# Convolved attention in a fused block: the scores of the first heads are moved ahead of the second batch's queries, keys and values, and PSUM banks are dealt out by use

## The chip, the cores and the metric

One core of a Trainium2 chip runs one program. The metric is device microseconds, the median of three runs. "PE" is TensorE, "DVE" VectorE, "ACT" ScalarE, "POOL" GpSimd and "SP" SyncE; "PEld" are TensorE's weight loads.

## The reference

A residual block of four parts runs on x of 32 sequences, 256 tokens each, 256 features, all in float32: cross attention to a context of 77 tokens, two layers of local attention with a gated feed-forward, a causal attention whose scores are convolved, and a gated channel mix. The change lies in the third part:

```python
x = x + _L0_xattn_ref(_layernorm(x), ctx, ctx, mask, ...)
x = x + _L0_ffn_ref(_layernorm(x), ...)              # two layers
x = x + _L1_xattn_ref(_layernorm(x), ctx, ...)       # the part that changes
x = x + _L1_ffn_ref(_layernorm(x), ...)

# _L1_xattn_ref, H = 16 heads of width 16, T = 256
q, k, v = heads(x @ Wq), heads(x @ Wk), heads(x @ Wv)
attn0 = where(mask, 0.0, q @ k.T * scale).reshape(1, B * H, T, T)
attn = conv_general_dilated(attn0, kernels, padding=1, feature_group_count=B * H)   # 3x3, one kernel per batch and head
attn = where(mask, -inf, attn)
out = (softmax(attn) @ v) @ proj_W + proj_b
```

The kernels of the convolution come from the context and are made once, ahead of the main loop.

## The kernel before

The main loop makes 16 passes, each with two sequences ("batches" 0 and 1) of two token tiles of 128. Every engine has its program written out by hand in the order in which it runs; semaphores tie them together. Nothing reorders it.

**Banks.** PSUM has eight banks. TensorE's program calls `take(key, read)` for each result: it picks the next bank of a ring, has TensorE wait for the semaphore that says the bank's last result has been read, and notes the new reader. Ring 0 holds banks 0 to 5, dealt in turn to nearly everything; ring 1 holds banks 6 and 7.

**The convolved attention, opening.** For each batch DVE adds the feed-forward's result, takes mean and variance (L1140 to L1148), POOL raises the variance to the power -0.5 (`scale`, L1502), and DVE normalises (L1155). TensorE transposes the normalised tokens (`to_features`, L453), ACT and DVE copy the halves out (L823, L1179), and TensorE multiplies with Wq and Wk (L481), one bank for each half of the features, both batches in it. Then come the values of all four tiles (L470). DVE moves queries and keys to SBUF (L1371, L1376), ACT the values (L929). Only then come the first four heads' scores (L709).

**The heads.** 32 heads (two batches of 16, table `CONV`) run through a pipeline of one loop over u, with `AHEAD` = 4. Each fp32 matmul leaves two records in the trace. For every even u TensorE makes scores of heads u+4 and u+5 (L709, key "s3"); for every u the convolution of head u+1 as products of POOL's four differences of the scores ("S4") with band matrices fetched by DMA, into two banks (L724: "c3m" for the middle, "c3o" for the outer ones, which the far mask of L728 closes); the transposes of head u-1's probabilities (L735, "t3"); and for every even u the product of heads u-4 and u-3 with the values (L749, "z3"). DVE masks the scores (`kept_scores`, L1402), adds the halves of the middle products (L1413, semaphore pq_ready), and joins them with the outer ones while it takes the minimum (L1423, e3_ready). ACT brings the third product over (`second_product`, L943 and L944), takes exponentials (L834, p3_ready) and copies the transposes back (`turned`, L842, pt3_ready); in its loop it does this in that order. POOL makes S4 (L1546, L1547).

**Work of the first batch inside the loop.** When batch 0's heads are done (u from 20), its outputs are turned to tokens (`heads_to_tokens`, L697, "zk"), divided by the sums (DVE L1186, L1188, `tokens_out`), transposed (`to_features` 7), projected (L470, "p3"), added to x (DVE L1386, `add_conv`, semaphore x3_ready), normalised again (moments, POOL's power, `normalised`) and transposed (`to_features` 8). All these take banks of ring 0, between those of the heads. Batch 1 has the same after the loop, and the channel mix follows.

Of the kernel before, what the change touches and what calls it, by code (L numbers as in the profile page):

```python
# [11 lines left out]
ALU = mybir.AluOpType  # L12
# [3 lines left out]
P = 128  # L16
B, T, D = 32, 256, 256
KD = D // P
# [24 lines left out]
RING = 6  # L43
# [26 lines left out]
def bass_cross_local_conv_mix_kernel(nc, a, out):  # L70

    with ExitStack() as ctx:
# [294 lines left out]
        def _(pe):  # L367
# [58 lines left out]
            with pe.Fori(0, ITERS) as it:  # L426
                turn, readers = [0, 0], {}
# [16 lines left out]
                def to_features(n, src, bb):  # L444

                    for m in range(KD):
                        b = take(("fT", n, m, bb), ((feat_a, feat_v)[m], feat_at(n, bb)))
# [13 lines left out]
                def to_tokens(key, reader, w, n=D, shift=False, src=None, col=0):  # L461

                    t = key[-1]
                    b = take(key, reader)
# [213 lines left out]
                for bb in range(NB):  # L678
                    to_features(6, xn, bb)
                    features_in(6, bb)  # L680
                    for m in range(KD):
                        to_columns(("q3", m), (qk3_ready, m), W["L1_xattn_Wq"], m, seq, part=bb)
                    for m in range(KD):
                        to_columns(("k3", m), (qk3_ready, KD + m), W["L1_xattn_Wk"], m, seq, part=bb)
                for t in range(NT):
                    to_tokens(("v3", t), (v3_ready, t), W["L1_xattn_Wv"])
                pe.wait_ge(qk3_ready, due(qk3_ready, it, 2 * KD - 1))
                pe.wait_ge(v3_ready, due(v3_ready, it, NT - 1))
                pe.wait_ge(ones3_ready, due(ones3_ready, it, 0))
                def heads_to_tokens(bb):  # L690

                    for i2 in range(2):
                        b = take(("zk", bb, i2), (tok_ready, tok_at(7, 2 * bb + i2)))
# [6 lines left out]
                for u in range(-AHEAD, len(CONV) + 3):  # L700
                    if u % 2 == 0 and u + AHEAD < len(CONV):

                        pair = [(u + AHEAD + i, CONV[u + AHEAD + i][1], take(("s3", u + AHEAD + i), (s0_ready, u + AHEAD + i))) for i in range(2)]
                        bb = CONV[u + AHEAD][0]
                        for jt in range(2):
                            for n, h, b in pair:
# [5 lines left out]
                                if jt == 1:  # L712
                                    last.then_inc(full_of(("s3", n)), 1)
# [993 lines left out]
```

## Time and profile before

| | |
|---|---|
| median of 3 runs | 7328.47 us (7327.27 to 7329.04) |
| profiled execution: its own time | 7323.5 us |
| its span, first to last instruction | 7321.6 us |
| mean granted clock of TensorE | 0.936 of full speed |
| TensorE matmuls busy | 6422.9 us |

The profiled execution is a single one, 5.0 us below the median. Times in the timelines are microseconds from the span's start. The second pass, of which most rows are, has its convolved attention from about 1003 to 1155; the passes follow each other every 438.7 us (the stores of the output stand at 737.7 and, fifteen passes later, at 7318.2).

### The profile page before, as it was taken

Reading aid. Unit: us, or ns where it says so; the run is one execution under the profiler, and the core shown is the slowest. Engines: PE = TensorE matmul, PEld = TensorE weight load, DVE = VectorE, ACT = ScalarE, POOL = GpSimd, SP = SyncE. Lnnn points to the kernel's source line nnn. Section 1 sums busy time; section 2 is a strip of 40 time slices with the busy share of each in tenths; the row PEclk is TensorE's granted clock in tenths of the full one; section 3 lists DMA queues with packets and bytes.
Section 4 is the critical chain, followed back from the end, with each engine's and each line's share of the span. In section 5 each row is a group of like instructions: output and inputs, shape, how many; then the busy total and the mean of one; then the engine's idle time right before and its main releaser. Section 6 shows DMA issues by size and latency. Waiting matters only on the chain.

```text
span 7321.6 us, 118379 instructions
## 1 busy us (share of the span) xinstructions
PE 6422.9 (88%) x38174; PEld 4994.1 (68%) x38430; DVE 4154.9 (57%) x11007; ACT 3187.2 (44%) x8480; POOL 2243.8 (31%) x2723
## 2 busy tenths in 40 slices
PE   6699898988989899898989989898898989989898
PEld 3477676766767677676766767677676766767677
DVE  4455556556555555556556555555656556555555
ACT  1244445344353444445354344444445354353444
POOL 0124233142323324233142423314232242423314
PEclk7799999999999999999999999999999999999999
DMA  3001010010100101010010101101010010101101
GB/s 109 7 7 43 7 37 19 7 49 1 48 7 24 31 7 43 7 39 17 8 47 1 49 7 26 30 7 46 4 39 17 9 46 1 49 7 26 30 7 45
DMA packets 313108, 184.20 MB, mean 25 GB/s; under 512 B 15252, under 2 KB 310164, under 8 KB 312468
## 3 DMA queue, kind: packets, MB, share of 16 engines
q1 hardware_dynamic: 312468, 176.08, 9.2%
q8 instruction: 351, 5.75, 0.3%
q14 instruction: 289, 2.37, 0.1%
HBM read 165.52 MB, written 10.52 MB: 24 GB/s over the span
## 4 chain that ended last, share of the span: by engine, by line
PE 40%; issue 39%; DVE 10%; POOL 7%; ACT 3%; POOLq 0%; DVEq 0%; ACTq 0%; DMA 0%; SPq 0%; another core or an unknown queue 0%
PE bank L724 11%; PE bank L470 4%; PE bank L481 4%; PE bank L709 3%; POOL e_cols L1511 2%; PE bank L735 2%; PE bank L673 2%; PE bank L749 2%; DVE h_cols L1282 2%; PE bank L645 2%; PE bank L592 2%; PE bank L624 1%; DVE ss L1269 1%; DVE o_cols L1291 1%; POOL o_cols L1546 1%
## 5 line engine op out<-in xcount | busy, mean ns | idle before, releaser
L724 PEld LDWEIGHTS bank<-qk_cols,o_cols 128*128 128x128 f32 x8192 | 1016.5, 202 | 250.4 <-issue 171.5
L724 PE MATMUL bank<-qk_cols,o_cols 128*128 128x129 f32 x8192 | 1108.8, 291 | 78.9 <-ACT e_cols L842 44.0
L834 ACT ACTIVATE e_cols<-e_cols,mx 128x256 f32<-128x256 f32 (+1 forms) x2048 | 859.3, 477 | 239.9 <-DVE mx L1196 227.8
L1502 POOL TENSOR_TENSOR rstd<-rstd,half 128x2 f32<-128x2 f32 x160 | 112.2, 701 | 2474.2 <-DVE rstd L1148 2474.2
L1546 POOL TENSOR_TENSOR o_cols<-h_cols 128x256 f32<-128x256 f32 x1024 | 614.5, 622 | 695.3 <-DVE h_cols L1402 618.6
L1413 DVE TENSOR_TENSOR e_cols<-bank,third 128x512 f32<-128x512 f32 x512 | 354.1, 692 | 808.2 <-ACT third L944 807.9
L1526 POOL TENSOR_TENSOR h_cols<-h_cols,rotl 128x256 f32<-128x256 f32 x512 | 545.4, 1085 | 801.0 <-DVE h_cols L1282 801.0
L470 PE MATMUL bank<-w_qkv,F 128*128 128x512 f32 x1536 | 685.2, 596 | 36.9 <-DVE h_cols L1282 25.8
L943 ACT COPY third<-bank 128x256 f32<-128x256 f32 x512 | 190.5, 372 | 1130.2 <-PE bank L724 1129.9
L481 PE MATMUL bank<-F,w_w 128*128 128x256 f32 x2816 | 621.0, 379 | 23.4 <-DVE F L1181 23.4
L842 ACT COPY e_cols<-bank 128x512 f32<-128x512 f32 (+1 forms) x1024 | 588.8, 577 | 112.7 <-PE bank L631 107.0
L481 PEld LDWEIGHTS bank<-F,w_w 128*128 128x128 f32 x2816 | 527.4, 189 | 102.3 <-ACT F L825 30.0
L1547 POOL TENSOR_TENSOR o_cols<-h_cols 128x512 f32<-128x512 f32 x512 | 574.7, 1122 | 0.0
L470 PEld LDWEIGHTS bank<-w_qkv,F 128*128 128x128 f32 x1536 | 283.3, 190 | 374.2 <-issue 290.8
L1196 DVE TENSOR_REDUCE mx<-e_cols 128x4 f32<-128x308 f32 (+2 forms) x640 | 384.8, 601 | 22.0
L836 ACT ACTIVATE e_cols<-e_cols,mx 128x77 f32<-128x77 f32 x1024 | 354.1, 348 | 93.4 <-DVE mx L1196 92.4
L1423 DVE CUSTOM_DVE_ANT_0 e_cols<-e_cols,bank 128x256 f32<-128x256 f32 x1024 | 388.3, 416 | 7.7 <-DVE e_cols L1413 7.7
L645 PE MATMUL bank<-V,e_cols 128*128 128x65 f32 x3072 | 392.0, 271 | 0.0
L1402 DVE TENSOR_TENSOR h_cols<-bank,keepT 128x512 f32<-128x512 f32 x512 | 329.9, 682 | 91.5 <-PE bank L709 48.8
L645 PEld LDWEIGHTS bank<-V,e_cols 128*128 128x128 f32 x3072 | 376.7, 193 | 2.4
L735 PE MATMUL bank<-w_ident,e_cols 128*128 128x128 f32 x2048 | 316.2, 278 | 51.1 <-DVE x L1386 38.9
L1345 DVE SCALAR_TENSOR_TENSOR h_cols<-bank,w_b,h_cols 128x512 f32<-128x512 f32 x192 | 144.0, 750 | 375.5 <-PE bank L481 321.6
(233 smaller groups left out, 11702.3 us busy)
## 6 DMA issues: line engine op xcount, KB each, us to landing
qk_cols<-tap_rows SPq DMA_DIRECT2D x512, 260.0 KB, 3.3
xin<-in_x SPq DMA_DIRECT2D x17, 512.0 KB, 3.5
out<-y SPq DMA_DIRECT2D x16, 512.0 KB
w_qkv<-in_L_ffn_wqkv SPq DMA_DIRECT2D x2, 1536.0 KB, 9.3
w_w<-in_w1p SPq DMA_DIRECT2D x2, 1408.0 KB, 13.3
ctxT<-in_ctxT SPq DMA_DIRECT2D x16, 154.0 KB, 3.2
tap_rows<-F SPq DMA_DIRECT2D x4, 514.0 KB, 7.2
w_w<-in_w2p SPq DMA_DIRECT2D x2, 768.0 KB, 12.7
```

The costliest lines, as they stand in the source:

```text
L470: last = mm(b[:, 0:n], lhs, w[:, k, col:col + n], start=k == 0, stop=k == KD - 1)
L481: last = mm(b[:, bb * T:(bb + 1) * T], w[:, k, m * P:(m + 1) * P], rhs(k, bb), start=k == 0, stop=k == KD - 1)
L645: last = mm(zs[h // 4][:, (h % 4) * (HD2 + 1):(h % 4 + 1) * (HD2 + 1)], PT[:, (u - 1) % PR, blk * P:(blk + 1) * P], V2[:, kt, h, :], start ...
L724: last = mm(b[:, lo:lo + P + 1], S4[:, (u + 1) % DR, n, jt, :], band[:, (u + 1) % BR, n, jt:jt + P + 1][:, ::-1], start=j == 0 and jt == 0 ...
L735: last = tp(b[:, (jt * 2 + i2) * P:(jt * 2 + i2 + 1) * P], E[:, (u - 1) % ER, i2 * T + jt * P:i2 * T + (jt + 1) * P], ident[:])
L834: last = f(e, e, ACT.Exp, bias=mx[:, u % ER, g:g + 1], scale=sign)
L842: copy(PT[0:rows, u % PR, :], bank_of(key)[0:rows, :]).then_inc(probs_turned, 1)
L1196: v.tensor_reduce(m, e, AX_X, ALU.max, negate=True).then_inc(ready, 1)
L1423: last = v.tensor_tensor_reduce(e[:, i, :], e[:, i, :], bank_of(("c3o", n))[:, i * T:(i + 1) * T], 1.0, HUGE, ALU.add, ALU.min, mx[:, n % ...
L1526: last = g.tensor_tensor(b4[:, :, lo:lo + HD2 // 2], q4[:, :, hi:hi + HD2 // 2], wide(rotl[:, l, t % 2, 2 * i + 1, lo:lo + HD2 // 2], [P, ...
L1546: g.tensor_tensor(S4[:, u % DR, n], after, middle, op)
L1547: last = g.tensor_tensor(S4[:, u % DR, 0:4:3].rearrange("p e j q -> p j q e"), s[:, :, 0:T].rearrange("p j (q e) -> p j q e", e=2), s[:, : ...
```

## The change

**Rings by use.** There are six rings over the same eight banks. In the convolved attention the scores have banks 0 and 1 (ring 2), the two results of the convolution share banks 2, 3 and 4 (ring 3), the transposes have bank 5 alone (ring 4), the heads' outputs 6 and 7 (ring 1), now taken singly, the second only when it is needed. The opening's second batch takes 2 to 5 (ring 5). The first batch's work inside the loop takes its banks from ring 3; after the loop ring 0 is used as before.

**Opening.** Queries and keys are made by batch: one bank for both halves of a batch's queries, one for its keys. Batch 0's queries, keys and values and the scores of heads 0 and 1 stand ahead of batch 1's queries and keys; heads 2 and 3 ahead of batch 1's values. On DVE three memsets move to the front, and the moving of queries and keys to SBUF goes by batch, between the normalisations and the first masks.

**Loop.** ACT copies the transposes of head u-2 at the head of its turn. DVE's and ACT's parts of batch 0's work are moved by one or two turns. POOL's power for the next pass's first norm moves from head 11 to head 14; that of batch 0's last norm from head 28 to behind head 31.

```diff
-RING = 6
+RINGS = ((0, 1, 2, 3, 4, 5), (6, 7), (0, 1), (2, 3, 4), (5,), (2, 3, 4, 5))
@@ TensorE
-                    b = turn[0] % RING if ring == 0 else RING + turn[1] % (8 - RING)
+                    b = RINGS[ring][turn[ring] % len(RINGS[ring])]
-                for bb in range(NB):
-                    to_features(6, xn, bb)
+                def queries_keys(bb):
+                    to_features(6, xn, bb, ring=5 * bb)
                     features_in(6, bb)
-                    ...
+                    for i, name in enumerate(("q", "k")):
+                        key = (name + "3", bb)
+                        b = take(key, (qk3_ready, 2 * bb + i), ring=5 * bb)
+                        for m in range(KD):
+                            for k in range(KD):
+                                last = mm(b[:, m * T:(m + 1) * T], W["L1_xattn_W" + name][:, k, m * P:(m + 1) * P], seq(k, bb), start=k == 0, stop=k == KD - 1)
+                        last.then_inc(full_of(key), 1)
+                def values(bb):
+                    for t in (2 * bb, 2 * bb + 1):
+                        to_tokens(("v3", t), (v3_ready, t), W["L1_xattn_Wv"], ring=5 * bb)
+                def scores(first):
+                    bb = CONV[first][0]
+                    if first % H == 0:
+                        pe.wait_ge(qk3_ready, due(qk3_ready, it, 2 * bb + 1))
+                    for jt in range(2):
+                        for n in (first, first + 1):
+                            b = take(("s3", n), (s0_ready, n), ring=2) if jt == 0 else bank_of(("s3", n))
+                            ...
+                queries_keys(0)
+                values(0)
+                scores(0)
+                queries_keys(1)
+                scores(2)
+                values(1)
-                for u in range(-AHEAD, len(CONV) + 3):
-                    if u % 2 == 0 and u + AHEAD < len(CONV):
+                for u in range(-1, len(CONV) + 3):
+                    if u >= 0 and u % 2 == 0 and u + AHEAD < len(CONV):
+                        scores(u + AHEAD)
-                            b = take((w, u + 1), (read, u + 1))
+                            b = take((w, u + 1), (read, u + 1), ring=3)
-                        b = take(("t3", u - 1), (pt3_ready, u - 1))
+                        b = take(("t3", u - 1), (pt3_ready, u - 1), ring=4)
-                            zs = [take(("z3", bb, hf), (zt_ready, 2 * bb + hf), ring=1) for hf in range(2)]
+                            zs = {}
+                        if at % 8 == 0:
+                            zs[at // 8] = take(("z3", bb, at // 8), (zt_ready, 2 * bb + at // 8), ring=1)
-                        heads_to_tokens(0)
+                        heads_to_tokens(0, ring=3)       # to_features(7), to_features(8) and p3 alike
@@ ACT
+                    if u >= 2:
+                        turned(u - 2, ("t3", u - 2), P, pt3_ready)
                     if u + 1 < len(CONV):
                         second_product(u + 1)
                     if u < len(CONV):
                         exponentials(u, u, 2, T, e3_ready, p3_ready, sign=-1.0)
-                    if u >= 2:
-                        turned(u - 2, ("t3", u - 2), P, pt3_ready)
-                    if u == H + 7:
+                    if u == H + 6:
                         features(7, 0)
-                    if u == H + 16:
+                    if u == H + 14:
                         features(8, 0)
@@ DVE
+                queries_keys(0)
+                features(6, 1)
+                kept_scores(0)
+                kept_scores(1)
+                queries_keys(1)
+                kept_scores(2)
+                kept_scores(3)
-                    if u == H + 7:
+                    if u == H + 6:
                         features(7, 0)
-                    if u == H + 10:
+                    if u == H + 9:
                         add_conv(0)
                         moments(5, 0, halves_of(x))
-                    if u == H + 5:
+                    if u == H + 4:
                         tokens_out(0)
@@ POOL
-                    if u == H // 2 + 3:
+                    if u == H // 2 + 6:
                         pool.wait_ge(x0_var, due(x0_var, it + 1, 0))
-                    if u == H + 12:
-                        scale(5, 0)
+                scale(5, 0)
                 scale(5, 1)
```

Three places in the engines' order follow. The first is TensorE's opening, from batch 0's queries (Wq) on; L709, in the changed kernel L705, are scores, and a row stands for so many equal instructions. Before:

```order
L481 MATMUL bank<-F,w_L_xattn_Wq 128x256 x4
L481 MATMUL bank<-F,w_L_xattn_Wk 128x256 x4
L452 REGISTER_ALU
L453 MATMUL bank<-w_ident,xn 128x128
L452 REGISTER_ALU
L453 MATMUL bank<-w_ident,xn 128x128 x3
L458 REGISTER_ALU
L481 MATMUL bank<-F,w_L_xattn_Wq 128x256 x4
L481 MATMUL bank<-F,w_L_xattn_Wk 128x256 x4
L470 MATMUL bank<-w_L_xattn_Wv,F 128x256 x8
L709 MATMUL bank<-h_cols,qk_cols 128x256 x8
```

Now, from the same place:

```order
L687 MATMUL bank<-F,w_L_xattn_Wq 128x256 x4
L687 MATMUL bank<-F,w_L_xattn_Wk 128x256 x4
L470 MATMUL bank<-w_L_xattn_Wv,F 128x256 x4
L705 MATMUL bank<-h_cols,qk_cols 128x256 x4
L452 REGISTER_ALU
L453 MATMUL bank<-w_ident,xn 128x128
L452 REGISTER_ALU
L453 MATMUL bank<-w_ident,xn 128x128 x3
L458 REGISTER_ALU
L687 MATMUL bank<-F,w_L_xattn_Wq 128x256 x4
L687 MATMUL bank<-F,w_L_xattn_Wk 128x256 x4
```

Half the values and the first pair's scores now stand ahead of batch 1's transposes; the second pair and the other values follow the last row shown.

The second place is TensorE inside the loop at u = 25, where batch 0's projection (L470, "p3") is worked in; each bank's number is kept, and behind it stand the semaphores that TensorE waits for. Before, from the second tile's projection to the transposes of head 25:

```order
L470 MATMUL bank1<-w_L1_xattn_proj_W,F 128x256 [waits e3_ready]
L470 MATMUL bank1<-w_L1_xattn_proj_W,F 128x256
L709 MATMUL bank2<-h_cols,qk_cols 128x256 [waits pq_ready,pt3_ready]
L709 MATMUL bank3<-h_cols,qk_cols 128x256
L709 MATMUL bank2<-h_cols,qk_cols 128x256
L709 MATMUL bank3<-h_cols,qk_cols 128x256
L724 MATMUL bank4<-qk_cols,o_cols 128x129 [waits e3_ready,s4_ready,band_in3]
L724 MATMUL bank4<-qk_cols,o_cols 128x129 x3
L724 MATMUL bank5<-qk_cols,o_cols 128x129 [waits pt3_ready]
L724 MATMUL bank5<-qk_cols,o_cols 128x129 x3
L728 MATMUL bank5<-far_m,ident_b 128x512
L735 MATMUL bank0<-w_ident,e_cols 128x128 [waits p3_ready,x3_ready]
```

Now, the same stretch:

```order
L705 MATMUL bank0<-h_cols,qk_cols 128x256 [waits s0_ready]
L435 REGISTER_ALU
L705 MATMUL bank1<-h_cols,qk_cols 128x256 [waits s0_ready]
L705 MATMUL bank0<-h_cols,qk_cols 128x256
L705 MATMUL bank1<-h_cols,qk_cols 128x256
L740 MATMUL bank2<-qk_cols,o_cols 128x129 [waits e3_ready,s4_ready,band_in3]
L740 MATMUL bank2<-qk_cols,o_cols 128x129 x3
L740 MATMUL bank3<-qk_cols,o_cols 128x129 [waits x3_ready]
L740 MATMUL bank3<-qk_cols,o_cols 128x129 x3
L744 MATMUL bank3<-far_m,ident_b 128x512
L751 MATMUL bank5<-w_ident,e_cols 128x128 [waits p3_ready,pt3_ready]
```

The outer products of head 27, which waited for ACT's copy of the transposes, now wait for DVE's reading of the projection (x3_ready); the transposes, which waited for that reading, now wait for their own last copy.

The third place is ACT at the end of the loop: L842 (now L862) is `turned`, L834 (now L854) an exponential, L823 (now L843) batch 0's `features(8, 0)`. Before, from the copy of head 28's transposes on:

```order
L842 COPY e_cols<-bank3 128x512 [waits bank_full3]
L830 REGISTER_ALU
L834 ACTIVATE e_cols<-e_cols,mx 128x256 [waits e3_ready]
L834 ACTIVATE e_cols<-e_cols,mx 128x256
L841 REGISTER_ALU
L842 COPY e_cols<-bank0 128x512 [waits bank_full0]
L841 REGISTER_ALU
L842 COPY e_cols<-bank3 128x512 [waits bank_full3]
L823 COPY F<-bank1 128x256 [waits bank_full1]
L842 COPY e_cols<-bank4 128x512 [waits bank_full4]
```

Now, from the exponentials of head 30 on:

```order
L854 ACTIVATE e_cols<-e_cols,mx 128x256 [waits e3_ready]
L854 ACTIVATE e_cols<-e_cols,mx 128x256
L840 REGISTER_ALU
L843 COPY F<-bank3 128x256 [waits bank_full3]
L861 REGISTER_ALU
L862 COPY e_cols<-bank5 128x512 [waits bank_full5]
L850 REGISTER_ALU
L854 ACTIVATE e_cols<-e_cols,mx 128x256 [waits e3_ready]
L854 ACTIVATE e_cols<-e_cols,mx 128x256
L861 REGISTER_ALU
L862 COPY e_cols<-bank5 128x512 [waits bank_full5]
```

The feature copy stands ahead of the last exponentials and of three copies of transposes, and those three copies share bank 5.

## Rows read from the trace of the kernel before

**Rows 1.** Page, part 1: busy time, share and instructions of each engine.

```profile
PE 6422.9 (88%) x38174; PEld 4994.1 (68%) x38430; DVE 4154.9 (57%) x11007; ACT 3187.2 (44%) x8480; POOL 2243.8 (31%) x2723
```

**Rows 2.** Groups of TensorE's matmuls by shape; last the idle time before them.

```profile
L724 PE MATMUL bank<-qk_cols,o_cols 128*128 128x129 f32 x8192 | 1108.8, 291 | 78.9 <-ACT e_cols L842 44.0 <-POOL o_cols L1547 34.9
...
L735 PE MATMUL bank<-w_ident,e_cols 128*128 128x128 f32 x2048 | 316.2, 278 | 51.1 <-DVE x L1386 38.9 <-issue 0.7
...
L709 PE MATMUL bank<-h_cols,qk_cols 32*128 32x256 f32 x2048 | 295.0, 409 | 52.2 <-DVE xn L1188 26.3 <-ACT F L823 13.1 <-issue 12.1
```

**Rows 3.** Busy time by stretch, second pass: PE, PEld, DVE, ACT, POOL, clock.

```profile
1060.00:1101.00 41.00, 40.68 (x323) 32.26 (x327) 25.86 (x84) 22.86 (x59) 27.67 (x37) 1.00 0.29 73
...
1022.00:1024.00 2.00, 2.00 (x9) 2.00 (x10) 0.59 (x1) 0.00 (x0) 2.00 (x4) 0.50 0.00 0
```

**Rows 4.** Timeline of the stage's opening, second pass (start, us, engine, ...).

```profile
1004.62 1.97 PE L481 MATMUL bank<-F,w_L_xattn_Wq 128*128 128x256 f32 x8 [0.56 <-ACT F L823]
...
1008.14 0.74 DVE L1155 TENSOR_SCALAR xn<-x,mv,rstd 128x256 f32<-128x256 f32 x2 [0.81 <-POOL rstd L1502]
...
1012.96 2.73 DVE L1376 TENSOR_SCALAR qk_cols<-bank,w_parity 128x512 f32<-128x512 f32 x4 [0.17 <-PE bank L481]
...
1013.62 3.62 PE L470 MATMUL bank<-w_L_xattn_Wv,F 128*128 128x256 f32 x16
...
1015.72 0.11 DVE L1381 MEMSET h_cols<- 128x64 f32 x1
...
1017.74 2.00 PE L709 MATMUL bank<-h_cols,qk_cols 32*128 32x256 f32 x16 [0.51 <-issue]
...
1021.92 3.40 PE L724 MATMUL bank<-qk_cols,o_cols 128*128 128x129 f32 x16 [2.18 <-POOL o_cols L1547]
...
1031.16 1.13 PE L709 MATMUL bank<-h_cols,qk_cols 32*128 32x256 f32 x8
```

**Rows 5.** Timeline of two undisturbed heads, second pass.

```profile
1082.01 1.13 PE L709 MATMUL bank<-h_cols,qk_cols 32*128 32x256 f32 x8
...
1083.07 2.05 PE L724 MATMUL bank<-qk_cols,o_cols 128*128 128x129 f32 x16
...
1085.17 0.60 PE L735 MATMUL bank<-w_ident,e_cols 128*128 128x128 f32 x4
...
1085.70 1.04 PE L749 MATMUL bank<-e_cols,h_cols 128*17 128x256 f32 x8
...
1086.68 2.05 PE L724 MATMUL bank<-qk_cols,o_cols 128*128 128x129 f32 x16
...
1087.17 0.42 DVE L1423 CUSTOM_DVE_ANT_0 e_cols<-e_cols,bank 128x256 f32<-128x256 f32 x1
```

**Rows 6.** Timeline where the first batch's end is worked in, second pass.

```profile
1101.29 1.09 PE L697 MATMUL bank<-w_ident,y 128*128 128x128 f32 x8
...
1122.27 1.89 PE L470 MATMUL bank<-w_L_xattn_proj_W,F 128*128 128x256 f32 x8
...
1128.44 1.16 PE L724 MATMUL bank<-qk_cols,o_cols 128*128 128x129 f32 x8 [2.12 <-ACT e_cols L842]
...
1132.03 1.11 PE L735 MATMUL bank<-w_ident,e_cols 128*128 128x128 f32 x4 [2.43 <-DVE x L1386]
...
1144.67 1.95 PE L724 MATMUL bank<-qk_cols,o_cols 128*128 128x129 f32 x16
```

**Rows 7.** Timeline of the last heads, second pass.

```profile
1146.38 0.91 ACT L834 ACTIVATE e_cols<-e_cols,mx 128x256 f32<-128x256 f32 x2
...
1148.18 0.66 PE L453 MATMUL bank<-w_ident,xn 128*128 128x128 f32 x4
...
1149.82 2.11 PE L749 MATMUL bank<-e_cols,h_cols 128*17 128x256 f32 x16
...
1149.96 0.38 ACT L823 COPY F<-bank 128x256 f32<-128x256 f32 x1
...
1150.22 0.60 ACT L842 COPY e_cols<-bank 128x512 f32<-128x512 f32 x1
```

More of the change, by code:

```diff
@@ L426, in _ @@
             with pe.Fori(0, ITERS) as it:
-                turn, readers = [0, 0], {}
+                turn, readers = [0] * len(RINGS), {}
                 def take(key, read, ring=0):
-                    b = turn[0] % RING if ring == 0 else RING + turn[1] % (8 - RING)
+                    b = RINGS[ring][turn[ring] % len(RINGS[ring])]
                     turn[ring] += 1
@@ L459, in features_in, with to_tokens @@
                     pe.wait_ge(feat_v, due(feat_v, it, feat_at(n, bb)))
-                def to_tokens(key, reader, w, n=D, shift=False, src=None, col=0):
+                def to_tokens(key, reader, w, n=D, shift=False, src=None, col=0, ring=0):
                     t = key[-1]
-                    b = take(key, reader)
+                    b = take(key, reader, ring)
                     for k in range(KD):
@@ L698, in heads_to_tokens @@
                         last.then_inc(full_of(("zk", bb, i2)), 1)
-                for u in range(-AHEAD, len(CONV) + 3):
-                    if u % 2 == 0 and u + AHEAD < len(CONV):
[L703 to L706, printed above, removed]
-                                r = (h // 2) % 4
-                                rows = slice(32 * r, 32 * r + 32)
-                                last = mm(b[:, jt * T:(jt + 1) * T],
-                                          KT3[rows, h // 8, h % 2, bb * T + jt * P:bb * T + (jt + 1) * P],
-                                          QT[rows, h // 8, bb * T:(bb + 1) * T], start=True, stop=True)
-                                if jt == 1:
-                                    last.then_inc(full_of(("s3", n)), 1)
+                for u in range(-1, len(CONV) + 3):
+                    if u >= 0 and u % 2 == 0 and u + AHEAD < len(CONV):
+                        scores(u + AHEAD)
                     if 0 <= u + 1 < len(CONV):
@@ L922, in _ @@
                     f(G[0:HR, HF % 2, :], b[64:64 + HR, :], ACT.Gelu, bias=W[f"b1{l}"][64:64 + HR, 2 * HF:2 * HF + 1]).then_inc(g_ready, 1)
-                features(6, 0)
-                features(6, 1)
-                ahead(ACT.Exp)
-                for t in range(NT):
-                    act.wait_ge(full_of(("v3", t)), full_at(("v3", t), it))
-                    b = bank_of(("v3", t))
-                    copy(V3[:, t, :, 0:HD], b[:, 0:D].rearrange("p (h d) -> p h d", h=H)).then_inc(v3_ready, 1)
+                for bb in range(NB):
+                    features(6, bb)
+                    if bb == 0:
+                        ahead(ACT.Exp)
+                    for t in (2 * bb, 2 * bb + 1):
+                        act.wait_ge(full_of(("v3", t)), full_at(("v3", t), it))
+                        b = bank_of(("v3", t))
+                        copy(V3[:, t, :, 0:HD], b[:, 0:D].rearrange("p (h d) -> p h d", h=H)).then_inc(v3_ready, 1)
                 def heads_out(n):
```

80 lines of the change are left out of this document (41 added, 39 removed).

## Prediction

> **What bounds the kernel now.** I read the page's busy shares first, then the groups of TensorE's matmuls with the idle time before them, then the busy time by stretch, and last the timeline of one pass at the places where that idle time falls. TensorE is busy for 88% of the span [rows 1]; the others are far below. In the middle of the convolved attention it is busy 40.68 of 41 us, with POOL at 27.67, DVE at 25.86 and ACT at 22.86 [rows 3]: there nothing but less TensorE work would help, and the change removes none. So a gain can only come from where TensorE stands still. The idle time before the stage's matmuls, divided by 16 passes, is one wait each: before the convolution 2.18 us for POOL's differences and 2.75 for ACT's copy of the transposes, before the transposes 2.43 for DVE's add into x, before the scores 1.64 for DVE's division and 0.82 for ACT's feature copy [rows 2]. The 2.18 us is the opening's [rows 4]; the 2.75 are 2.12 beside the projection [rows 6] and 0.63 that is left; the others lie where batch 0's end is worked in.
>
> Idling costs a second time. After the opening's wait the convolution's 16 records took 3.40 us [rows 4] where they take 2.05 [rows 5], and the granted clock was 0.50 of full speed, the 1.2 GHz level, in those two microseconds [rows 3]. After the 2.43 us wait the transposes took 1.11 us [rows 6] against 0.60 [rows 5].
>
> **Price list.** From one start to the next in two undisturbed heads [rows 5]: a pair's scores 1.06 us (1082.01 to 1083.07), one head's convolution 2.10, transposes 0.53, a pair's heads' outputs 0.98. The two heads take 2 x 2.10 + 2 x 0.53 + 1.06 + 0.98 = 7.30. A group of eight records of Wq, Wk or values is 1.81, half of the 3.62 for sixteen [rows 4].
>
> **The opening.** Before, from batch 0's first Wq record at 1004.62 to the scores of the fourth pair at 1031.16 are 26.5 us [rows 4]. Now I lay the new order out from the same start. Batch 0's queries, keys and values: 3 x 1.81, to 1010.05. The first scores need DVE's three evacuations of batch 0, which stand behind batch 1's normalisation. That ended at 1008.88 [rows 4]; the three memsets ahead of it are at most 0.11 each [rows 4], so 1009.2. Four evacuations took 2.73, so three take 2.05, with some 0.1 for the signal: 1011.3. TensorE stands for 1.2 us. Scores to 1012.4; four transposes 0.66 [rows 7] and their copy to SBUF about 0.5 (0.38 [rows 7] and the signals) to 1013.5; queries and keys to 1017.1; scores of heads 2 and 3 to 1018.2; values to 1020.0. DVE has masked heads 0 and 1 between 1013.5 and 1015 and POOL has had over 4 us for the first differences, so the 2.18 us wait finds its work done. Then convolution 2.10, scores 1.06, two convolutions, transposes 0.53: 1027.9. That is 3.3 us before 1031.16. The 0.63 left of ACT's copy came from the ring in which the convolution's bank followed the transposes' bank; they now have separate rings, so it goes too. Opening: 3.9 us per pass. Ends: 4.5 if the 1.2 us stand shrinks to half, 2.5 if the clock falls there (3.40 - 2.05 = 1.35 more).
>
> **Batch 0's end inside the loop.** Before, from the first head's tokens at 1101.29 to the end of the last convolution (1144.67 + 2.10) are 45.5 us [rows 6]. The work in it at the prices above: ten convolutions 21.0, nine transposes 4.8, three pairs of scores 3.2, four pairs of outputs 3.9, the tokens 1.09 and the projection 1.89 [rows 6], one set of feature transposes 0.66 [rows 7]: 36.5. What waits remain? Each inserted result takes a bank of the ring of three, so the next convolution's first bank is the one that DVE joined last. In an even turn DVE ends that 2.42 us after the convolution (1087.17 + 0.42 against 1085.17 [rows 5]), say 2.5 with the signal; TensorE comes back to it after transposes, outputs and the insertion: 0.53 + 0.98 + 1.09 = 2.60 for the tokens, no wait, and 0.53 + 0.98 + 0.66 = 2.17 for the features, 0.35. The projection's bank is wanted by head 27's outer products: after the last tile DVE needs one add and the signal, some 0.6, and TensorE has scores and four middle records, 2.1, first. ACT's copy and DVE's division come a turn earlier and have as much. So 36.9 instead of 45.5: 8.6 us per pass, of which 7.0 are the waits and the rest the slow records behind them. Ends: 9.0 with no wait at all; 5.8 if one wait of the present kind stays (2.12 [rows 6] and some clock).
>
> **The last heads.** This is the part that pays. ACT now stops at `features(8, 0)` before it copies head 29's transposes, and the transposes of heads 29, 30 and 31 share one bank. With T = 1146.8 for the end of the last convolution: the feature transposes begin at 1148.18, T + 1.4 [rows 7]; ACT copies at T + 1.9 to 2.3 and only then head 29's transposes, to 2.9 (0.60 [rows 7]). TensorE transposes head 30, to 3.5; ACT takes head 31's exponentials (0.91 [rows 7]) to 3.8 and copies head 30 to 4.4; TensorE transposes head 31 to 5.0, then the outputs of heads 28 and 29 to 6.0, and of 30 and 31 to 7.0. Before, these ended at 1149.82 + 2.11, T + 5.2 [rows 7]. Loss 1.8 us, and all that follows hangs on those outputs. Ends: 0 (if ACT gets to the feature copy without waiting) and 3.3 (if the stands make the clock fall, 1.35 to 1.5 more).
>
> **The rest.** POOL's two powers move behind heads that it has time for: where the first now stands POOL is busy 27.67 of 41 us and TensorE loses nothing [rows 3], so 0; uncovered it would be one small POOL instruction. ACT's copy at the head of its turn fills the time in which ACT waits for the middle product: 0. SP sends the same band transfers on the same events. The count of instructions is the same but for registers.
>
> **Sum.** 3.9 + 8.6 - 1.8 = 10.7 us per pass, 171 over 16. The profiled execution took 7323.5, so 7152; the median of the runs is 5.0 above it: 7157.
>
> **Rivals.**
>
> *The clock falls once more, or one wait stays.* The opening's 1.2 us and the last heads' two stands are new. Against it: the falls that the rows show came behind 2.18 and 2.43 us. It takes 2 to 3.5 us per pass off the gain: 7190 to 7213. 19%.
>
> *The last heads cost nothing,* and the waits inside the loop vanish altogether: up to 13.5 per pass, 7112; I give 7112 to 7130. 10%.
>
> *The waits only move.* The inserted work still shares banks with the convolution, now among three instead of six, so the same readers could hold the same banks as long: 7328. Against it are the margins of 1.5 us above, and that each reader now comes a turn earlier. 4%.
>
> *One bank for the transposes is too few: slower.* Its place is every head: transposes of head n wait for ACT's copy of head n-1. They follow each other every 3.65 us (7.30 / 2), so the copy has 3.1 us; it needs 0.60, and ACT's work is 22.86 us of 41 [rows 3], so it should wait for TensorE, not the reverse. If it is late by more than 10.7 / 32 = 0.33 us a head, the gain is gone; if the copy lay bare (0.60 and 0.1 for the signal, less nothing), 0.7 x 32 x 16 = 358 us make it 7515. The same would hold for the three banks of the convolution, whose reader ends 2.5 us after a convolution while the bank is wanted at 0.53 + 0.98 + 2.10 + 0.53 + 1.06 = 5.2. 5%, with ends from 7343 on.
>
> The Trainium skill speaks for this rival: its page "Perfetto Trace Analysis" (Matmul Optimizations) wants all eight banks at work for as much parallelism as there is, and (Matmuls) independent groups to rotate through banks so that one's evacuation lies beside the next one's matmuls. By that rule a kind with a single bank would run bare, and the time would be the 7515 just worked out. The rows speak against it so far, since between two groups of transposes other kinds fill 3.1 us, and the stretch in rows 3 cannot show a single bank because there is none in it.
>
> **How the numbers follow.** Forecast 7157, 60%, its own range 7130 to 7185 (1.7 us per pass to either side). The 2% left lie between 7213 and 7328. From 7112 to 7213 I have 60 + 19 + 10 = 89%; the ends lie at the bounds of the costs, and leave out the old kernel's time and anything slower. 0.2% is 15 us, about what a measurement of this kernel can tell from no change. Faster 0.91, same 0.04, slower 0.05.
>
> **What would show it.** In the profile after: idle time before the convolution's matmuls on POOL and on ACT's copy near 0; before the transposes nothing on DVE's add into x, but some 0.8 us per pass on ACT's copy, at the last two heads; before the scores about 1.2 us per pass on DVE's evacuation of the keys; the opening from first Wq to fourth pair near 23 us; from the tokens to the last convolution near 37; clock 1.00 in both stretches. What would make me wrong: an idle time before the transposes or the convolution that comes with every head, or a granted clock of 0.50 in the opening or after the last heads.

## The result, and the profile after

The changed kernel takes 7107.92 us (median, 7103.28 to 7110.73), the kernel before beside it 7327.87: 0.9703 of it, 95% interval 0.9686 to 0.9719. The profiled execution fell from 7323.5 to 7110.7, by 212.8 us or 13.3 per pass. Forecast were 10.7 per pass and 7157. The time lies 22 us below the forecast's own range (7130 to 7185) and 4 us below 7112, the low end of all that was held likely.

The page's busy times and the groups of TensorE's matmuls with the idle time before them, after, answer to [rows 1, 2]:

```profile
PE 6362.3 (89%) x38430; PEld 4932.2 (69%) x38430; DVE 4155.8 (58%) x11007; ACT 3235.8 (46%) x8480; POOL 2252.5 (32%) x2723
```

```profile
L740 PE MATMUL bank<-qk_cols,o_cols 128*128 128x129 f32 x8192 | 1041.7, 280 | 6.6 <-DVE mx L1452 6.5
...
L751 PE MATMUL bank<-w_ident,e_cols 128*128 128x128 f32 x2048 | 309.0, 273 | 22.5 <-ACT e_cols L862 22.5
L705 PE MATMUL bank<-h_cols,qk_cols 32*128 32x256 f32 x2048 | 289.9, 400 | 14.0 <-DVE qk_cols L1394 14.0
```

Before the convolution (now L740) 78.9 us became 6.6, before the transposes (L751) 51.1 became 22.5, before the scores (L705) 52.2 became 14.0. And 60.6 us less of TensorE's busy time are the same matmuls at a higher clock: the convolution's took 1108.8, now 1041.7. (The trace of before has 256 records fewer, so it is a little more than that.)

The opening after, second pass, in the timeline:

```profile
989.48 1.97 PE L687 MATMUL bank<-F,w_L_xattn_Wq 128*128 128x256 f32 x8 [0.56 <-ACT F L843]
...
995.77 1.13 PE L705 MATMUL bank<-h_cols,qk_cols 32*128 32x256 f32 x8 [0.87 <-DVE qk_cols L1394]
...
1004.57 1.95 PE L740 MATMUL bank<-qk_cols,o_cols 128*128 128x129 f32 x16
...
1012.36 1.13 PE L705 MATMUL bank<-h_cols,qk_cols 32*128 32x256 f32 x8
```

The first convolution has no wait and no slow record; one wait of 0.87 us for DVE's keys is new. From the first Wq to the fourth pair are 22.88 us, where [rows 4] has 26.54. In the end of batch 0 one short wait is left, before head 24's convolution:

```profile
1081.63 1.09 PE L724 MATMUL bank<-w_ident,y 128*128 128x128 f32 x8
...
1091.06 2.02 PE L740 MATMUL bank<-qk_cols,o_cols 128*128 128x129 f32 x16 [0.40 <-DVE mx L1452]
...
1115.97 1.95 PE L740 MATMUL bank<-qk_cols,o_cols 128*128 128x129 f32 x16
```

From the tokens to the start of the last convolution are 34.34 us against 43.38 [rows 6]. The last heads have the two stands, each on ACT's copy of the transposes. The first copy is late because the feature copy (the row at 1119.95) came ahead of it; the second stand is that of two heads' transposes back to back on one bank, which run e3 keeps without the first and run e5, with two banks, loses:

```profile
1119.48 0.66 PE L453 MATMUL bank<-w_ident,xn 128*128 128x128 f32 x4
1120.86 0.66 PE L751 MATMUL bank<-w_ident,e_cols 128*128 128x128 f32 x4 [0.73 <-ACT e_cols L862]
1122.20 0.66 PE L751 MATMUL bank<-w_ident,e_cols 128*128 128x128 f32 x4 [0.68 <-ACT e_cols L862]
1122.78 1.79 PE L769 MATMUL bank<-e_cols,h_cols 128*17 128x256 f32 x16
...
1119.95 0.37 ACT L843 COPY F<-bank 128x256 f32<-128x256 f32 x1 [1.36 <-PE bank L453]
1120.22 0.59 ACT L862 COPY e_cols<-bank 128x512 f32<-128x512 f32 x1
```

**Pass by pass.** One pass does not show where 2.6 us more than forecast come from, so I took the same six stretches in every pass, between the starts and ends of the matmul groups named (means over the first 15 passes, us; the same stretches for each run below):

| stretch | before | after | e1 | e2 | e3 |
|---|---|---|---|---|---|
| early stages: context's keys to the second feed-forward's end | 262.10 | 261.94 | 261.64 | 261.30 | 261.92 |
| opening: to the fourth pair's scores | 29.29 | 24.34 | 24.33 | 29.95 | 24.11 |
| steady heads: to the first head's tokens | 70.13 | 69.27 | 70.14 | 69.27 | 69.27 |
| batch 0's end: to the end of the last convolution | 45.67 | 36.29 | 45.72 | 36.26 | 36.29 |
| last heads: to the end of the outputs | 5.30 | 6.65 | 5.30 | 6.65 | 5.70 |
| behind: to the next pass | 26.34 | 27.29 | 26.17 | 26.94 | 26.31 |

Before and after differ by 4.95 + 0.86 + 9.38 - 1.35 - 0.95 + 0.16 = 13.05 us per pass, 209 of the 213. The opening is not the same in all passes. Three of before, then two of after, in the view by stretch (length, busy TensorE, granted clock, where 1.00 is 2.4 GHz and 0.50 is 1.2; what lies between is a mix of the two):

```profile
1003.62:1031.16 27.54, 23.24 (x135) 0.94 0.07 17
1440.53:1471.30 30.77, 26.25 (x136) 0.83 0.06 15
2315.05:2343.87 28.82, 24.30 (x135) 0.88 0.07 17
```

```profile
988.48:1012.36 23.88, 21.88 (x135) 1.00 0.08 20
1412.52:1438.09 25.57, 23.57 (x135) 0.93 0.07 18
```

Before, five passes have the 27.5 us of the first row, three some 28.8 and eight 30.8; idle time is nearly the same in all (4.3 to 4.5 us in these rows), the clock is not. The forecast was read from the pass of the first row, one of the cheapest. After, eleven have 23.9 and five 25.6.

### The profile page after: what moved, and what is told of

It reads as the page before. It is cut to its first block, busy times and chain, and to the rows that moved or that the text cites. A ratio compares the mean times of both kernels' runs of the same rounds, so it can differ in the third digit from the quotient of the medians.

```text
span 7108.9 us, 120267 instructions
## 1 busy us (share of the span) xinstructions
PE 6362.3 (89%) x38430; PEld 4932.2 (69%) x38430; DVE 4155.8 (58%) x11007; ACT 3235.8 (46%) x8480; POOL 2252.5 (32%) x2723
## 4 chain that ended last, share of the span: by engine, by line
PE 45%; issue 35%; DVE 11%; POOL 6%; ACT 3%; POOLq 0%; DVEq 0%; ACTq 0%; SPq 0%; DMA 0%
PE bank L740 12%; PE bank L470 5%; PE bank L481 4%; PE bank L705 4%; POOL e_cols L1541 2%; PE bank L751 2%; PE bank L673 2%; PE bank L769 2%; DVE h_cols L1303 2%; PE bank L645 2%; PE bank L592 2%; PE bank L624 2%; DVE ss L1290 1%; DVE o_cols L1312 1%; PE bank L744 1%
## 5 line engine op out<-in xcount | busy, mean ns | idle before, releaser
L740 PEld LDWEIGHTS bank<-qk_cols,o_cols 128*128 128x128 f32 x8192 | 955.5, 191 | 163.8 <-issue 162.1
L740 PE MATMUL bank<-qk_cols,o_cols 128*128 128x129 f32 x8192 | 1041.7, 280 | 6.6 <-DVE mx L1452 6.5
L854 ACT ACTIVATE e_cols<-e_cols,mx 128x256 f32<-128x256 f32 (+1 forms) x2048 | 860.4, 478 | 241.0 <-DVE mx L1217 227.8
L470 PE MATMUL bank<-w_qkv,F 128*128 128x512 f32 x1536 | 685.4, 596 | 37.3 <-DVE h_cols L1303 26.3
L862 ACT COPY e_cols<-bank 128x512 f32<-128x512 f32 (+1 forms) x1024 | 593.7, 580 | 133.4 <-PE bank L631 106.9
L470 PEld LDWEIGHTS bank<-w_qkv,F 128*128 128x128 f32 x1536 | 283.9, 191 | 375.2 <-issue 290.9
L843 ACT COPY F<-bank 128x256 f32<-128x256 f32 x224 | 82.7, 369 | 563.4 <-PE bank L453 556.6
L673 PE MATMUL bank<-w_w,h_cols 128*128 128x256 f32 x1536 | 336.7, 379 | 0.0
```

The lines of the kernel that those rows point to most:

```text
L470: last = mm(b[:, 0:n], lhs, w[:, k, col:col + n], start=k == 0, stop=k == KD - 1)
L673: last = mm(b[:, 0:D], HH[:, k, t * P:(t + 1) * P], W[f"w2{l}"][:, k, :], start=k == 0, stop=k == HF)
L740: last = mm(b[:, lo:lo + P + 1], S4[:, (u + 1) % DR, n, jt, :], band[:, (u + 1) % BR, n, jt:jt + P + 1][:, ::-1], start=j == 0 and jt == 0 ...
L854: last = f(e, e, ACT.Exp, bias=mx[:, u % ER, g:g + 1], scale=sign)
L862: copy(PT[0:rows, u % PR, :], bank_of(key)[0:rows, :]).then_inc(probs_turned, 1)
```

## The experiments

Each was timed beside the kernel before, whose median was 7302 to 7317 on these chips; in brackets stand the share of it and its 95% interval. Two changed kernels are compared by their times (7107.92 above, 7103.53 in e11 on another chip) or by stretches.

**e1 and e2, the two halves.** e1 has the new opening and the loop of before (one ring for all but the outputs, the old turns on DVE, ACT and POOL):

```diff
-RINGS = ((0, 1, 2, 3, 4, 5), (6, 7), (0, 1), (2, 3, 4), (5,), (2, 3, 4, 5))
+RINGS = ((0, 1, 2, 3, 4, 5), (6, 7))
```

> The new opening alone; in the loop the one ring of six banks, the old turns of DVE, ACT and POOL. Theory (the 2.5 us per pass by which the gain went past the forecast are mostly clock: the row of before from which the opening was sized is a pass with the fewest slow microseconds): the opening gains 5.0 us per pass, 29.3 to 24.3 as the means over the passes of both traces say, so 7328 - 79 = 7249. Rival (the surplus comes from the loop): the opening gains the 3.3 of the forecast, 7275.

Measured 7231.52 (0.9878, 0.9863 to 0.9893), 83 us less than before: the theory. e2 has the opening of before (features, queries and keys of both batches, then all values) and the new loop:

```diff
-                queries_keys(0)
-                values(0)
-                scores(0)
-                queries_keys(1)
-                scores(2)
-                values(1)
+...
+                scores(0)
+                scores(2)
```

> The opening of before, with the banks by use, the earlier insertions and ACT's and POOL's new order in the loop. Theory: 0.9 before the tokens and 9.4 behind them gained, 1.35 lost at the last heads and 1.0 behind them in the slower clock, 7.9 us per pass, so 7201. Rival (the surplus comes from the loop): 9.9 per pass or more, 7170 or below. If the two halves need each other, the gains of the two runs fall short of 213 in sum.

Measured 7182.28 (0.9816, 0.9802 to 0.9829), 132 us less, nearest to the theory's 126. The gains add up: 216, against 214 (e11) and 220 for the whole change. The table shows each half where it should be, the other stretches nearly as before (e2's opening is 0.66 longer). The surplus over the forecast sits mostly in the opening.

**e3, the last heads.** ACT's feature copy back behind head 30's copied transposes:

```diff
-                    if u == H + 14:
+                    if u == H + 16:
                         features(8, 0)
```

> The changed kernel with ACT's feature copy of the next stage back behind head 30's copied transposes. Theory: the first of the two stands of TensorE at the last heads (0.73 us) goes, the second (0.68, one bank, transposes back to back) stays; with what the clock gives back behind it 0.7 to 1.7 us per pass, 7081 to 7097. Rival: the next stage waits for the late feature copy as long as is saved: 7108.

Measured 7073.58 (0.9665, 0.9652 to 0.9678), 30 to 34 us below the changed kernel's two medians (7103.53 in e11, 7107.92), 2.0 per pass, a little more than expected. Its timeline keeps one of the two stands:

```profile
1115.96 0.66 PE L453 MATMUL bank<-w_ident,xn 128*128 128x128 f32 x4
1116.45 0.60 PE L751 MATMUL bank<-w_ident,e_cols 128*128 128x128 f32 x4
1117.73 0.66 PE L751 MATMUL bank<-w_ident,e_cols 128*128 128x128 f32 x4 [0.68 <-ACT e_cols L862]
```

0.95 us of it lie in the last heads and 0.98 in the stretch behind, which nothing in the edit shortens. After the change the clock there was lower, as the same stretch before and after (second pass) shows:

```profile
1151.92:1178.09 26.17, 17.03 (x73) 0.93 0.07 22
```

```profile
1124.57:1152.05 27.48, 18.55 (x73) 0.83 0.07 22
```

So much is shown: the two stands cost 1.35 where they are, and the stretch behind is 0.95 longer on the mean, by slow records. That these follow from the stands is not shown. The last heads take 6.65 in every pass after, but the stretch behind falls into two groups: 27.4 to 27.9 (18.6 busy) in eleven passes, and 25.9 to 26.4 (16.9 busy), as before, in the four others that are followed by a pass. These four have the slow opening of 25.6, so a pass has one of the two slow stretches, not both. The third pass after:

```profile
1550.30:1576.73 26.43, 16.86 (x74) 0.93 0.07 23
```

And e5 below, which has no stand at the last heads, has the slow stretch behind them in eight of fifteen passes; e3, with one stand, has it in three. The third pass of e5, the last heads and the stretch behind:

```profile
1544.62:1549.75 5.13, 5.13 (x42) 1.00 0.00 0
1549.75:1577.74 27.99, 18.64 (x74) 0.88 0.06 21
```

What sets the clock there stays open.

**e4, ACT's order.** The turned copy last in ACT's turn, as before the change, the single bank kept:

```diff
-                    if u >= 2:
-                        turned(u - 2, ("t3", u - 2), P, pt3_ready)
                     if u + 1 < len(CONV):
                         second_product(u + 1)
                     ...
+                    if u >= 2:
+                        turned(u - 2, ("t3", u - 2), P, pt3_ready)
```

> The changed kernel with ACT's old order inside a turn: the copy of the transposes behind the middle product and the exponentials, with one bank for the transposes. Theory (the one bank is enough only because the copy stands first in its turn): transposes wait for the copy at every head; bank to bank the loop is transposes 0.53, outputs or scores 1.0, half a convolution 1.0, the two middle copies 0.6, exponentials 0.9, the copy 0.6 and signals, some 4.8 us against 3.6, so 1.2 us x 32 heads x 16 passes, 610 us and some clock: 7700 to 7900. Rival (ACT has time, its order is worth nothing): 7108.

Measured 7653.28 (1.0461, 1.0447 to 1.0475), slower than the kernel before and 545 us above the changed one, 1.07 per head. That is the theory's mechanism at a little less than its price (1.2, and 7700 or more):

```profile
L751 PE MATMUL bank<-w_ident,e_cols 128*128 128x128 f32 x2048 | 336.5, 287 | 540.6 <-ACT e_cols L862 540.6
```

The wait comes with every head and explains the loss by itself. Stands of about 1.06 us, one per head, did not lower the clock in the steady heads (second pass):

```profile
1044.91:1136.93 92.02, 71.28 (x542) 1.00 0.23 59
```

In the last heads it fell in some passes: they take 9.5 to 9.7 us in eight of the sixteen (granted clock 0.82 in the second) and 8.64 in the others.

**e7, the convolution's ring.**

```diff
-RINGS = (..., (0, 1), (2, 3, 4), (5,), ...)
+RINGS = (..., (0, 1), (2, 3), (5,), ...)
```

> The changed kernel with two banks instead of three for the convolution and what is inserted in it. Theory (a ring is long enough when its readers end before TensorE comes back; with two banks the middle's bank is read long before, the outer's about when it is wanted): no stand or 0.1 us in an ordinary head, about 0.5 at each of the four insertions and some more behind them, 2.5 to 4 us per pass: 7150 to 7175. Rival (by the number of banks alone the reader's time lies bare in every head): 1 us x 512 or more, above 7600.

Measured 7168.12 (0.9819, 0.9806 to 0.9833), 60 us above the changed kernel and in the range of the theory.

```profile
L740 PE MATMUL bank<-qk_cols,o_cols 128*128 128x129 f32 x8192 | 1067.5, 283 | 35.8 <-DVE mx L1452 20.8 <-DVE e_cols L1442 8.5
```

29 us more of idle time than after, not 512. The steady heads take 71.29 and batch 0's end 38.24: 2.0 us more in each, so the insertions are only half of it. Of the Trainium skill's wish for all eight banks at work ("Perfetto Trace Analysis", Matmul Optimizations) the runs bear out this much: too few banks cost, but how much goes by when the reader ends, not by their number. One bank is nearly free, or costs 545 us, as ACT's order has it.

**e8, POOL's powers** at their old places:

```diff
-                    if u == H // 2 + 6:
+                    if u == H // 2 + 3:
 ...
-                scale(5, 0)
+                    if u == H + 12:
+                        scale(5, 0)
                 scale(5, 1)
```

> The changed kernel with POOL's two powers at their old places. Theory (POOL's differences are ready over a head early, so its stand for DVE's moments costs TensorE nothing): 7108. Rival (with the insertions a turn earlier the power of the second one stands in POOL's order until DVE has the moments, and the differences come late once per pass): up to 1 us per pass, 7124.

Measured 7101.96 (0.9725, 0.9711 to 0.9738); all stretches of the attention as after, steady heads 69.27 and batch 0's end 36.29. The place is worth nothing, as forecast; the share is larger than 0.9703 because the kernel before was faster on this chip (7302.27).

**e5, e6 and e12, a better version, and a trap.** e5 is e3 with two banks for the transposes, one for the outputs:

```diff
-RINGS = ((0, 1, 2, 3, 4, 5), (6, 7), (0, 1), (2, 3, 4), (5,), (2, 3, 4, 5))
+RINGS = ((0, 1, 2, 3, 4, 5), (6, 7), (0, 1), (2, 3, 4), (5, 7), (2, 3, 4, 5), (6,))
-                            ... (zt_ready, 2 * bb + at // 8), ring=1)
+                            ... (zt_ready, 2 * bb + at // 8), ring=6)
```

> The run with the late feature copy (7074), and the transposes on two banks: the outputs now use one bank, and their second bank goes to the transposes. Theory (what is left of the loss at the last heads is the single bank, when two heads' transposes follow each other): from the end of the last convolution to the end of the outputs 5.30 us as before the change instead of 5.70, 6 us over the passes, and as much again from the clock behind it: 7060 to 7068. Rival (the outputs' one bank makes TensorE wait for ACT's copy of a finished bank, three times per pass): 7074 or more.

Measured 7126.90 (0.9762, 0.9748 to 0.9775): 53 us worse than e3. The last heads did what the theory said (5.14), but the early stages, which no edit touches, took 264.29. A pass lost 3.1 us: 2.4 there and, by a lower clock, 0.7 each in the opening (24.78) and behind the last heads (26.96), less the 0.6 gained at these. In the groups of e3, then of e5, the wait that grew is that of the local attention's scores for ACT's turned queries and keys, which comes once in each of its two layers:

```profile
L624 PE MATMUL bank<-qk_cols 128*128 128x128 f32 (+1 forms) x1024 | 215.4, 343 | 68.5 <-ACT o_cols L888 68.5
...
L1308 DVE TENSOR_TENSOR o_cols<-h_cols,rotl 128x512 f32<-128x512 f32 x256 | 177.2, 692 | 14.4
```

```profile
L624 PE MATMUL bank<-qk_cols 128*128 128x128 f32 (+1 forms) x1024 | 219.8, 348 | 99.8 <-ACT o_cols L888 99.8
...
L1308 DVE TENSOR_TENSOR o_cols<-h_cols,rotl 128x512 f32<-128x512 f32 x256 | 211.4, 826 | 20.2
```

DVE's rotation went from 692 to 826 ns: 64 of its 256 took 1.23 us. The timeline of e3, then of e5, at the same place of a pass:

```profile
799.26 0.69 DVE L1303 TENSOR_TENSOR h_cols<-bank,rr 128x512 f32<-128x512 f32 x1
799.98 0.69 DVE L1308 TENSOR_TENSOR o_cols<-h_cols,rotl 128x512 f32<-128x512 f32 x1
...
800.03 2.37 POOL L1556 TENSOR_TENSOR h_cols<-h_cols,rotl 128x256 f32<-128x256 f32 x2 [1.29 <-DVE h_cols L1303]
```

```profile
798.71 0.69 DVE L1303 TENSOR_TENSOR h_cols<-bank,rr 128x512 f32<-128x512 f32 x1
799.52 1.23 DVE L1308 TENSOR_TENSOR o_cols<-h_cols,rotl 128x512 f32<-128x512 f32 x1
...
799.48 1.86 POOL L1556 TENSOR_TENSOR h_cols<-h_cols,rotl 128x256 f32<-128x256 f32 x2 [1.28 <-DVE h_cols L1303]
```

In e3 DVE's rotation starts 0.05 us ahead of POOL, in e5 0.04 behind, and then takes 0.54 longer, while POOL's two instructions take 1.86 instead of 2.37. The Trainium skill ("SBUF — State Buffer", SBUF: two separate sides) says that the two share a port pair, which the one that starts first holds for its whole instruction; the rows agree, since whichever starts second is the longer one. What moved DVE is a register instruction: a semaphore counts the fills of a bank over all passes; other banks, other fills per pass, and the register instructions for the awaited counts stand elsewhere. Between division (L1303) and rotation there are eight per pass in e5's trace where e3's has four. Where one stands, the rotation starts 0.81 or 0.82 us after the division's start, elsewhere 0.72, also where e3 has the same wait without a register. The 64 slow rotations are those behind the four new ones, in each of 16 passes.

e6 is e5 with the feature transposes of batch 1 ahead of the first scores:

```diff
                 def queries_keys(bb):
-                    to_features(6, xn, bb, ring=5 * bb)
                     ...
+                to_features(6, xn, 0)
                 queries_keys(0)
                 values(0)
+                to_features(6, xn, 1, ring=5)
                 scores(0)
                 queries_keys(1)
```

> The same with the feature transposes of batch 1 put ahead of the first scores instead of behind them. Theory (the 0.87 us that TensorE stands there for DVE's evacuation of the keys is free time): the 0.66 us of the transposes go into it, 0.6 x 16 = 10 us below the run with two banks for the transposes, and the few passes in which the clock falls there lose it: up to 15. Rival (queries and keys of batch 1 wait for ACT's and DVE's copies as long as is saved): no difference to that run.

Measured 7073.88 (0.9689, 0.9676 to 0.9703), 53 us below e5, over three times what was expected. The opening takes 22.69 in every pass, with no slow record, instead of 24.78; the stretch behind the last heads gained 0.9 as well and has no slow pass left, though nothing was changed there; the early stages gained 0.4. e12 is e6 with that wait ahead of the division:

```diff
+                            if t >= 2:
+                                dve.wait_ge(full_of((("qT", "kT")[i], l, t - 2)), ...)
                             ...
                             tt(q4, ..., ALU.mult).then_inc(qn_ready, 1)
                             dve.wait_ge(qn_ready, own(qn_ready, it))
-                            if t >= 2:
-                                dve.wait_ge(full_of((("qT", "kT")[i], l, t - 2)), ...)
```

> The run of the filled opening with two banks for the transposes (7074, early stages 264 us per pass), with one edit in the local attention: DVE waits for the transposed queries or keys of two tiles before, and works out the register for that wait, ahead of its division by the norms instead of between the division and the rotation. Theory (the 2 us per pass come from that register instruction, behind which DVE's rotation meets POOL's): early stages 262 again, 7074 - 2.0 x 16 = 7042. Rival (the new banks cost the early stages something else, or the wait only moves): 264 and 7074.

Measured 7059.05 (0.9666, 0.9653 to 0.9679).

```profile
L624 PE MATMUL bank<-qk_cols 128*128 128x128 f32 (+1 forms) x1024 | 218.5, 347 | 73.7 <-ACT o_cols L889 73.7
...
L1309 DVE TENSOR_TENSOR o_cols<-h_cols,rotl 128x512 f32<-128x512 f32 x256 | 177.1, 692 | 8.7
```

The rotation is back at 692 ns, all 256 start 0.72 us after the division, and 26 of the 31 us of waiting are gone: that the register instruction made the collision is shown. The time gave back 15 us of the 32 that were expected; the early stages took 263.01 instead of 262, and the rest of the difference, which is at a lower clock, stays open.

**e9, e10 and e11.** e9 is the changed kernel with the late copy of e3 and the filled opening of e6, and its own banks. Against e6:

```diff
-RINGS = (..., (5, 7), (2, 3, 4, 5), (6,))
+RINGS = (..., (5,), (2, 3, 4, 5))
-                            ... (zt_ready, 2 * bb + at // 8), ring=6)
+                            ... (zt_ready, 2 * bb + at // 8), ring=1)
```

> The late feature copy and the filled opening, with the banks of the changed kernel (one bank for the transposes, two for the outputs). In the two runs with two banks for the transposes the stages ahead of the convolved attention, which no edit touches, took 264 us per pass instead of 262, with 2 us more of TensorE's wait for ACT's turned queries and keys. Theory (that is an accident of register instructions, which the fills per bank move about on DVE and which shift its meetings with POOL; without new banks it is gone): 262 again, and 7074 - 1.4 x 16 = 7051 for the opening of 22.7 us instead of 24.1. Rival (the opening's filling or the late copy shifts the early stages as well): 264 and 7074 or more.

Measured 7038.03 (0.9625, 0.9612 to 0.9638), the fastest and 13 us below the theory: opening 22.70, early stages 261.20, last heads 5.70, and 26.04 behind them. e10 is e9 with the outputs of heads 28 and 29 before head 31's transposes:

```diff
-                    if 1 <= u <= len(CONV):
-                        b = take(("t3", u - 1), (pt3_ready, u - 1), ring=4)
 ...
-                    if u >= 4 and u % 2 == 0:
+                    for early in (True, False):
+                        if u >= 4 and u % 2 == 0 and (u == len(CONV)) == early:
 ...
+                        if early:
+                            if 1 <= u <= len(CONV):
+                                b = take(("t3", u - 1), (pt3_ready, u - 1), ring=4)
```

> The same with the outputs of heads 28 and 29 ahead of the last head's transposes on TensorE, so that the single bank is copied out while TensorE works. Theory: the last stand (0.68 us) goes, the outputs end 5.1 to 5.3 us after the last convolution instead of 5.7, 0.4 to 0.6 per pass: 7041 to 7046. Rival (the last outputs then wait for ACT's copy of head 31 instead, and the end does not move): 7051.

Measured 7045.69 (0.9631, 0.9618 to 0.9644), in the theory's range by luck, since e9 itself is 13 us below the 7051 from which it was worked out; beside e9 nothing is gained, and the rival holds. The last heads took 5.93 instead of 5.70:

```profile
1118.84 1.04 PE L763 MATMUL bank<-e_cols,h_cols 128*17 128x256 f32 x8 [0.68 <-ACT e_cols L865]
```

The stand of 0.68 us moved to the last outputs, which now lie bare behind head 31's copy.

e11 is the changed kernel again, beside these two.

> The changed kernel once more, beside these two on one chip, since the median of the kernel before was 7328, 7315 and 7302 on the chips so far. Both theories: 7108, and the same share of the kernel before, 0.970. The difference of the other two to it is what they are worth.

Measured 7103.53 (0.9706, 0.9693 to 0.9719). e9 is 65 us below it on the same chip.

## Why the prediction was short

The mechanism was right, and each wait went where it was said to go. What failed is the size of the term on the opening: 3.9 us per pass in the sum, 5.81 measured. The misses of the other terms come to 0.4 in sum, since one of them is a loss.

- **The opening** (forecast 3.9 per pass). Measured 4.95 and, with the copies of the transposes in the steady heads, 5.81. The layout itself was good: 23 us forecast, 22.88 measured, the stand 0.87 for 1.2. But the time before, 26.5 us, was taken from one pass, in which the clock fell least; the mean over the passes is 29.29 - 27.54 = 1.75 us more. After the change the mean is only 0.46 above the same pass (24.34 and 23.88). e1 has the same 4.96 by itself. Why the clock falls further in some passes than in others stays open.
- **Batch 0's end** (8.6). Measured 9.38, above the end of 9.0. The one wait left is 0.40, where 0.35 was forecast, and before head 24's convolution as said. The mean before is 0.34 above the pass that was read, and the work after took some 0.4 less than was laid out.
- **The last heads** (-1.8). The two stands are there, 0.73 and 0.68, and cost 1.35. A slower clock in the stretch behind, 0.95 more, was not in the sum; with it they come to 2.3, between 1.8 and the end of 3.3, which put this loss to the stands. That it is theirs is not shown (e3, e5, e6). The idle time on ACT's copy was told as some 0.8 per pass; it is 1.4.
- **The rest** (0). True of POOL (e8). ACT's order was put at 0 as well, and it is what the single bank rests on: without it the change is a loss (e4).
- **Rivals.** The time is nearest to that of "the last heads cost nothing", but this did not happen. "The clock falls once more" did, in the opening or behind the last heads, one of the two in each pass, and was outweighed by what the clock had cost before. "One bank is too few" is refuted for this order of ACT and true for the other. "The waits only move" is refuted by the three groups of idle time.
- **The range** bounded each cost by rows of one pass; its low end had to hold the spread between passes too: with 1.75 more for the opening it would have been some 28 us lower, and 21 with the 0.46 taken off.

## What to carry to other kernels

Before a stall is priced from one iteration, take the same stretch in all of them: idle time may be equal while the clock behind it is not, and the mean is what the change gives back. A slow stretch that comes in some passes and not in others, behind the same stands, is not explained by them alone. A ring of banks is long enough when its reader ends before the writer returns, so price the reader's place in its engine's order, not the number of banks; a single bank may serve every steady turn and stand bare at the end of the loop, where nothing lies between two uses. When an edit changes the times of stages that it does not touch, look for what it shifts by a tenth of a microsecond.

## What was not expected of the hardware

- The same program with the same waits has three lengths of the opening before, 27.5, 28.8 and 30.8 us, at granted clocks of 0.94, 0.88 and 0.83.
- A start 0.04 us behind POOL's instead of 0.05 ahead makes DVE's rotation take 1.23 us instead of 0.69; with 64 such meetings TensorE waited 31 us more, of which 26 went with them (e12).
- Stands of about 1.06 us at every head (e4) left the clock of the steady heads at full speed (1.00), while the stretch behind the last heads was slow in half of the passes of e5, which has no stand there.
- After the change each of the fifteen passes is slow either in the opening (25.6 us) or behind the last heads (27.4 to 27.9); with the stand in the opening half filled (e6) it is slow in neither.
